# Other engines for the 8-row parts of two divided loads, and 56 short transfers behind four stores

## What was changed

In the second and the fourth divided load of x the short transfer into `words` is issued between the part of 120 rows and the part of 8 rows instead of behind both. By the kernel's constants the 8 rows then run on DMA engines 13 to 4 instead of 4 to 11. Behind stores 5, 20, 45 and 61 (the last) SyncE issues 14 transfers of 2 to 15 rows with 3 to 16 words each from x into new rows of `words`, and waits for all 56 at the end, ahead of its waits for the stores.

```diff
+MARKED = (5, 20, 45, STORES - 1)
@@
-        words = sbuf("words", [16, len(CUTS), X_BATCH, WORDS], fp32)
+        words = sbuf("words", [(1 + len(MARKED)) * 16, len(CUTS), X_BATCH, WORDS], fp32)
@@
+        marks = words[:, :, :, :].rearrange("p n t w -> p (n t w)")
+        marks_loaded = sem("marks_loaded")
@@ block.sync
             for n in range(STORES):
                 store(n)
+                if n in MARKED:
+                    row = (1 + MARKED.index(n)) * 16
+                    for rows in range(2, 16):
+                        at = sum(range(3, rows + 1))
+                        sp.dma_start(marks[row:row + rows, at:at + rows + 1],
+                                     x_rows_of[0:rows, 0, 0:rows + 1]).then_inc(marks_loaded, 16)
+            sp.wait_ge(marks_loaded, 16 * 14 * len(MARKED))
@@ block.gpsimd
-                for lo, hi in x_rows(tile // X_BATCH):
+                parts = x_rows(tile // X_BATCH)
+                for part, (lo, hi) in enumerate(parts):
+                    if part > 0 and shifts % 2 == 1:
+                        shifts += 1
+                        load_words(CUTS[shifts], shifts)
+                        parts = []
                     nc.gpsimd.dma_start(x_sb[lo:hi, buf:buf + X_BATCH, 0:F * D],
                                         x_rows_of[lo:hi, tile:tile + X_BATCH, :]).then_inc(
                                             pair_loaded[buf // X_BATCH], 16)
-                if tile // X_BATCH in PARTED:
+                if len(parts) > 1:
                     shifts += 1
                     load_words(CUTS[shifts], shifts)
```

## What the kernel has to compute

```python
B, F, D = 2048, 32, 64                       # P = F * (F - 1) // 2 = 496 pairs
idx_i, idx_j = np.triu_indices(F, k=1)
vi = inputs[:, idx_i, :]                     # inputs: (2048, 32, 64) fp32
vj = inputs[:, idx_j, :]
vidots = jnp.einsum('bpd,pde->bpe', vi, W)   # W: (496, 64, 64) fp32
return vidots * vj                           # (2048, 496, 64) fp32
```

## Baseline

| what | before |
|---|---|
| median of 3 runs | 674.14 us (673.39 to 674.33) |
| profiled execution's own time | 674.88 us |
| its span in the profile | 673.1 us |
| DVE busy | 596.2 us, 89% |
| PE busy | 581.8 us, 86% |
| ACT busy, POOL busy | 98.0 us, 10.9 us |
| moved by DMA | 285.43 MB, mean 424 GB/s |
| DMA packets | 12849, of them 1680 under 512 B |
| HBM read, written | 24.91 MB, 260.05 MB |

### Its profile

The page is one execution under the profiler, slowest core; times in us unless marked ns, Lnnn a source line. Parts: engine busy times, 40 slices in busy tenths (PEclk is TensorE's granted clock), DMA queues, the critical chain, the costliest instruction groups (busy, mean ns, idle before and its releaser), DMA issues.

```text
span 673.1 us, 7553 instructions
## 1 busy us (share of the span) xinstructions
PE 581.8 (86%) x3136; PEld 325.1 (48%) x3136; DVE 596.2 (89%) x976; ACT 98.0 (15%) x97; POOL 10.9 (2%) x22
## 2 busy tenths in 40 slices
PE   5989997999969989699987999879998898999850
PEld 3554544545435454354544445544454545445430
DVE  2989997999979999799987999879998899999880
ACT  2111110111102011110211102011110111112000
POOL 0000010000000001000000001000010000000000
PEclk9999998899989999899997999889997899999885
DMA  9999999999999999999999999999999999999996
GB/s 366 426 433 431 429 423 428 437 432 429 426 433 422 434 433 425 431 426 435 428 416 436 426 433 428 415 436 431 433 422 414 428 434 431 433 436 428 431 430 288
DMA packets 12849, 285.43 MB, mean 424 GB/s; under 512 B 1680, under 2 KB 1680, under 8 KB 2192
## 3 DMA queue, kind: packets, MB, share of 16 engines
q1 hardware_dynamic: 10800, 272.37, 94.7%
q0 software_dynamic: 2016, 12.59, 4.5%
HBM read 24.91 MB, written 260.05 MB: 423 GB/s over the span
## 4 chain that ended last, share of the span: by engine, by line
DVE 47%; DMA 46%; PE 3%; issue 1%; ACT 0%; DVEq 0%
DVE ring L279 47%; DMA y<-ring 46%; PE psum L208 2%; PE psum L193 1%; DMA x_sb<-x 1%; ACT x_t L263 0%; ACT x_t L261 0%; ACT x_t L262 0%; DVEq L250 0%; DVEq L108 0%
## 5 line engine op out<-in xcount | busy, mean ns | idle before, releaser
L279 DVE TENSOR_TENSOR ring<-psum,x_sb 128x1024 f32<-128x1024 f32 (+15 forms) x976 | 596.2, 689 | 57.4 <-DMA y<-ring 41.9
L208 PE MATMUL psum<-w_sb,x_t 64*128 64x512 f32 (+7 forms) x2880 | 545.1, 502 | 56.4 <-DVE ring L279 40.9
L208 PEld LDWEIGHTS psum<-w_sb,x_t 64*128 64x128 f32 x2880 | 295.8, 193 | 287.0 <-DVE ring L279 216.2
L261 ACT COPY x_t<-psum 128x1024 f32<-128x1024 f32 x32 | 32.4, 1012 | 521.8 <-PE psum L193 521.8
L193 PE MATMUL psum<-ident,x_sb 128*128 128x128 f32 x256 | 37.5, 293 | 11.6 <-DVE ring L279 5.4
L193 PEld LDWEIGHTS psum<-ident,x_sb 128*128 128x128 f32 x256 | 29.4, 148 | 37.4 <-DVE ring L279 30.4
L262 ACT COPY x_t<-psum 64x1024 f32<-64x1024 f32 x32 | 32.3, 1008 | 0.4
L263 ACT COPY x_t<-psum 64x1024 f32<-64x1024 f32 x32 | 32.1, 1003 | 0.4
L301 POOL DMA_DIRECT2D x_sb<-x x10 | 6.7, 672 | 485.9 <-DVE ring L279 485.9
L291 POOL DMA_DIRECT2D words<-x x6 | 3.5, 585 | 0.3 <-issue 0.3
L261 ACT ACT_TABLE_LOAD x1 | 1.3, 1283 | 0.7 <-PEq L322 0.7
## 6 DMA issues: line engine op xcount, KB each, us to landing
y<-ring SPq DMA_DIRECT2D x62, 4096.0 KB, 20.5
x_sb<-x POOLq DMA_DIRECT2D x4, 1920.0 KB, 29.4
w_sb<-w SPq DMA_DIRECT2D x4, 1024.0 KB, 11.7
x_sb<-x POOLq DMA_DIRECT2D x2, 2048.0 KB, 30.4
x_sb<-x SPq DMA_DIRECT2D x3, 1024.0 KB, 24.9
w_sb<-w SPq DMA_DIRECT2D x2, 1280.0 KB, 18.6
w_sb<-w SPq DMA_DIRECT2D x1, 768.0 KB, 6.8
x_sb<-x SPq DMA_DIRECT2D x1, 544.0 KB, 3.7
```

The source lines that it names most:

```text
L208: product = nc.tensor.matmul(in_psum(slot, lo, hi), x_t[rows, entry(LEFT[lo], h), :], w_sb[rows, col:col + (hi - lo) * D], start=True, sto ...
L261: nc.scalar.copy(x_t[:, same, :], turned)
L279: last = nc.vector.tensor_tensor(in_ring(place + lo % FILL, hi - lo), in_psum(n % SLOTS, lo, hi), right_factors(tile, lo, hi), ALU.mult)
```

## Measured

The kernel now needs 0.88% more time.

The changed kernel takes 680.18 us (median, 679.36 to 680.68); the kernel before took 674.16 us beside it. The ratio is 1.0088, 95% interval 1.0076 to 1.0100. The forecast was 675.7 us with a range up to 679.0: the direction was right, the size was less than a third of it.

What follows compares the result with a forecast made beforehand. The prediction took the DMA transfers to bound the kernel: 674.1 us before, plus 2.3 for short packets, plus 0.4 for the last group's landing, minus 1.1 for the moved 8-row parts, gave 675.7 us, range 673.3 to 679.0.

Steps and rivals of the forecast that it cites:

- What bounds the kernel: Whole kernel: the transfers set the time; DMA engines are 100% busy at about 430 GB/s from 20 to 665 us.
- Fourteen issues of 332 ns are 4.6 us, less than the queue's lead: SyncE behind a marked store: 14 short issues at 332 ns take 4.6 us, less than the queue's lead of stores.
- I allow 0.4 us for its landing: End of the kernel: the last group stands behind the last store, and its landing adds 0.4 us.
- The short packets' own cost, 2.3 us: DMA engines: 1372 added short packets, 86 for each engine, cost 1.3 to 3.4 us, middle 2.3.
- the very price of the prediction: DMA engines: 27 ns for each short packet, rounding 15 to 40, from the two queues' engine time per MB.
- A gain of 1.1 us from the moved 8-row parts: Divided loads of x: engines 5 to 11 get two 16 KB rows fewer; at most 1.2 us gained, 1.1 in the sum.
- The prediction's way to the faster side, 673.6 us: Short packets hide or cost 10 ns and engines 5 to 11 ended last: 673.6 us; faster by over 0.2%: chance 0.15.

## Afterwards

### Why the prediction was wrong: the issues' time and the wait at the end

**The main cause.** The 56 short transfers cost the 6 us: with the loads left in their old order the kernel was 5.2 us slower, and with the loads' order changed alone it was not slower at all. They cost it in two places. The larger part, 4.0 of the 5.8 us between the profiled spans, comes before the last store lands. SyncE needs 1.06 us in the median to issue one short transfer, 15 to 18 us for a group of 14, and the next store is due 9.7 us after the last. So three stores are issued some 6 to 9 us late, and the DMA engines, which are busy at about 430 GB/s in the kernel before, run out of stores; three stores made late by a wait alone cost 1.9 us. The added short packets take the DMA engines' time too, about 1.6 us when no store is late. The smaller part, 1.8 us, comes behind the last store's landing: the kernel also waits for the 14 short transfers behind that store, and they land 2.2 us after it. With 7 short transfers in each group instead of 14 the issues take about 8 us, no store is late, the last store lands at 672.3 us as before the change, and the kernel takes 675.4 us beside 674.7: +0.7 us, all of it behind the last store. With all 56 transfers, but spread over three stores each, it takes 676.7 us. With the third group moved to a place where no load of x runs, the engines stand idle a third of 10 us there, and the short transfers' issues lie on the chain of waits.

**What bounds the kernel:** right. The transfers do; PE and DVE stayed at about 580 and 597 us busy in both kernels.

**"Fourteen issues of 332 ns are 4.6 us, less than the queue's lead":** this is the step that failed. The prediction put SyncE's issuing of the short transfers at no cost. 332 ns was the issue of a 4 MB store, read from the stores' row and carried over to another kind of transfer; the changed kernel's trace shows 1061 ns for a short transfer. The comparison was also made with the wrong time, that of what the queue still holds when the next store is due: what the issues must fit in is the time to the next store, 9.7 us. What lies beyond that eats the lead of the queue, about one store more, and 15 to 18 us of issues eat nearly all of it. Three stores made as late by a wait, without any short transfer, cost 1.9 us (interval 1.2 to 3.0). The trace of the kernel before had a warning: its 128-row loads of x and W on SyncE take longer to issue than stores do, 3.49 us for seven and 1.43 us for three, starts to end, so the cost of an issue was plainly not one number. The Trainium skill, page "DMA: Bandwidth & Descriptors", section "Issuing engines are not separate DMA queues", calls the sequencer's time to start a transfer "usually small relative to the DMA itself". For a store the trace agrees, 0.33 us against 20 us to landing, and for one short transfer too where its landing is on record (those of 16 rows: 0.98 us against 13.7 us in the median). What counted here was another comparison, fourteen issues in a row against the 9.7 us to the next store.

**"I allow 0.4 us for its landing", of the last group:** a term that was too small. The stretch from the last store's landing to the end of the span grew from 0.8 to 2.5 us, 1.8 us more; with the group's quarter of the 2.3 us for packets the prediction had about 1.0 us there. The 1.8 us were read from traces, as no run left out the last group alone, but six traces bear it out: SyncE's last wait for short transfers is 1.9 to 2.0 us in the three kernels with 14 transfers of 2 to 15 rows behind the last store, 2.7 us with 14 of 16 rows, 1.0 us with 7 and 0.7 us with 4; without any there is no such wait. The slow issue is not its reason: where the last one was issued at 673.0 us instead of 664.1, in the run with the third group moved, the wait was 1.9 us all the same. What sets it stayed open.

**The short packets' own cost, 2.3 us:** about right, but by luck. There are 952 packets, not 1372. Spread so that no store is late, they cost 2.0 us (1.3 to 2.8), of which the trace puts 0.4 behind the last store's landing; the other 1.6 us are 1.6 x 16 / 952 = 27 ns each, the very price of the prediction. But that price was worked out from the difference between the two queues, 38.5 and 37.4 us of engine time per MB, and most of this difference is that of their large packets: 309 ns for 8 KB is 37.7 us per MB, 1213 ns for 32 KB is 37.0. Nor is it one price: 504 short packets in groups of 7 did not make the last store land later at all.

**A gain of 1.1 us from the moved 8-row parts:** not found. With the order changed alone the kernel took 674.27 us beside 674.67, ratio 0.9995 with an interval of 0.9985 to 1.0004. That DMA engines 5 to 11 end last was assumed; the rows showed only that some engine does. No record here says on which engine a packet ran, so which engines got the 8 rows is not shown either. The prediction's way to the faster side, 673.6 us, does not come out of its own terms: 674.1 - 1.1 is 673.0 us with the short packets hidden, and 673.9 with 86 packets of 10 ns.

**How the 6.0 us divide.** Late stores alone cost 1.9 us, the short packets with no store late 1.6 us, and the end 1.8 us (this one by the profiled execution). That makes 5.3 us; the other 0.7 us is less than the intervals of these runs leave open. If it is real, one thing that the trace shows may be part of it: the short packets stand in the queue in front of the late store. Behind store 45 the next store was issued at 510.66 us and its packets started in numbers 5.4 us later, while a load of x had the engines nearly to itself at about 230 GB/s, with 8 KB packets of 580 ns instead of 309; with the wait alone they started 4.2 us after the issue. The Trainium skill, page "DMA: Bandwidth & Descriptors", section "Queues, rings and completion order", says that each DMA engine takes turns between the queues that have work, packet by packet; that short packets and the load's packets start side by side from 510 to 518 us agrees with it.

### What to carry to other kernels

Where one engine issues the transfers that keep the DMA engines fed, each further transfer on it must be priced by its own issue time, taken from a transfer of the same kind, and a group of them must end before the next large one is due. Seven of 1.1 us fitted into 9.7 us and made no store late; fourteen did not, and made three late by 6 to 9 us. The same small transfers, spread over several large ones or issued from an engine with time to spare, should be tried before their number is cut (only the first was tried here: +2.0 us). And what is issued behind the last large transfer and waited for lies open at the end: here fourteen small transfers there cost 1.8 us, four 0.4 us.

### What the runs showed of the hardware that was not expected

- The issue time of a short load isn't constant: mostly 1.03 to 1.08 us behind store 5, 1.2 us in the second half of the group behind store 20, up to 1.66 us behind store 45 while a load of x ran, but 0.38 to 0.60 us behind the last store. It doesn't depend on the rows (16 rows: 981 ns in the median). In the run with 7 to a group the last group too took 1.1 us each, at the same place in the program, and so it did with the third group behind store 50, so that the compute engines had stopped isn't the reason. What sets it stayed open.
- A short packet lasts 9 to 13 ns in the records, but the 32 KB packets beside many of them grow: at 89 to 92 us from 1216 ns in the kernel before to 1370 to 1490 ns on average, and with 16 rows, at 90 to 92 us, to 1950 to 2290 ns.
- A DMA share of 1.0 doesn't mean full flow. Between 512 and 516 us the engines were busy by the records at 226 to 234 GB/s, because nearly all packets but the short ones were 8 KB reads at nearly twice their usual time. With late stores and no short packets at all, such reads moved 238 GB/s at a share of 0.83. GB/s has to be read beside the share.
- Short loads queued behind a large store are reported complete well after it, although their packets are over: in the changed kernel the last packet of stores and short loads ended at 676.1 us, the last store's completion came at 676.3, and the last short load's at 678.5.
